# Accumulating the result in DRAM inside the loop, with weighted expert rows in two scatters, instead of combining it at the end

### What is the reference?

```python
xn = _layernorm(x, axis=-1)                      # x: (8, 1024, 256) float32
x = x + attention(xn) + ffn(xn)

# attention: 16 heads of 16, q and k RMS-normalised, window of 64 keys back
invalid = (col > row) | (row - col >= 64)
attn = softmax(where(invalid, -inf, scores) + log(fitness)[..., None])   # a constant per row: drops out
out = (attn @ v) @ wo + bo

# ffn: 8 experts, 2 per token; rows sorted by expert, cut into 8 equal chunks
topk_vals, topk_idx = jax.lax.top_k(xf @ Wr.T, 2)
w = softmax(topk_vals)
sort_idx = argsort(topk_idx.reshape(-1));  rev = sort_idx // 2
chunks = xf[rev].reshape(8, S // 8, 256)         # S = 16384 rows
h = gelu(einsum('ecd,edf->ecf', chunks, W1));  eo = einsum('ecf,efd->ecd', h, W2)
out = zeros((N, 256)).at[rev].add(eo * sw[:, None])
```

### Which lines change?

The result in DRAM begins as a copy of x. In each turn the expert rows, already multiplied by their router weight, are added to it by accumulating indirect DMAs: one pair for the rows that come first of their token's two in the order, one pair for those that come second (in each pair the factor of the other kind is zero, and its target is the row of another unit). A turn's attention tile is added by another accumulating DMA in the following turn. The weights travel as two more columns of the normalised rows. The loop runs through the last tile, and the combining is gone. In the opening the constants are made between groups, the router's products repeat the 8 columns 8 times, and the one-hot blocks have three buffers and no transposed copy.

```diff
-            for g in range(NG):
-                sp.wait_ge(s["xn_low"], g + 1)
-                sp.wait_ge(s["xn_high"], g + 1)
-                sp.dma_start(xn_t[:, g * G4:(g + 1) * G4, :], xn_all[:, g * G4:(g + 1) * G4, :]).then_inc(s["xn_written"], 16)
-
+            for k in range(INIT):
+                sp.dma_start(out_flat[k], x_flat[k]).then_inc(s["out_begun"], 16)
+
+            def store_normed(half):
+                sp.wait_ge(s["xn_high"], (half + 1) * NG // 2)
+                sp.wait_ge(s["weighted"], half + 1)
+                for g in range(half * NG // 2, (half + 1) * NG // 2):
+                    sp.dma_start(xn_t[:, g * G4:(g + 1) * G4, :], xn_all[:, g * G4:(g + 1) * G4, :]).then_inc(s["xn_written"], 16)
+
+            store_normed(0)
...
-            def load_x(t):
-                sp.wait_ge(s["acc_done"], t + 1)
-                sp.dma_start(xres[:, :], xt[:, bass.ds(t, 1), :]).then_inc(s["xres_loaded"], 16)
-
-            with sp.Fori(0, NE - 1) as e:
...
+            with sp.Fori(1, NE) as e:
+                sp.wait_ge(s["w_split"], e * PIECES)
+                for k in range(2):
+                    load_piece(e, k)
+                for k in range(2):
+                    sp.wait_ge(s["w_split"], e * PIECES + k + 1)
+                    load_piece(e, k + 2)
+            sp.wait_ge(s["out_begun"], 16 * INIT)
+            sp.wait_ge(s["first_added"], 16 * US * NT)
+            sp.wait_ge(s["second_added"], 16 * US * NT)
+            sp.wait_ge(s["attn_added"], 16 * NT)
...
+            pool.sem_inc(s["ident_made"], 1)
...
+            CONSTANTS = {2: numbers, 3: lambda: mask_half(0), 4: lambda: mask_half(1), 5: selectors, 6: wide_order}
...
+            def factors(u):
+                wait("xg_loaded", (u + 1) * (16 * US))
+                nc.gpsimd.tensor_tensor(factor.rearrange("p (w n) -> p w n", w=2), xg[:, :, D:ROW].rearrange("p n w -> p w n"),
+                                        second[:, bass.ds(u, 1), :, :].rearrange("p o w n -> p (o w) n"), ALU.mult).then_inc(s["factor_ready"], 1)
+
             gather(0, base0)
             rms_norm(0, base0)
+            pool.wait_ge(s["masks_made"], 1)
+            factors(0)
             wait("gT_ps", 1)
             gather(1, base0)
             base0 += 4
-
-            def expert_rows(u):
-                wait("y_free", u + 1)
-                wait("y_evicted", u + 2)
+            wait("target_made", 1)
+            wait("out_begun", 16 * INIT)
+
+            def next_places(u):
+                nc.gpsimd.tensor_copy(places[:, :], target[:, bass.ds(u, 1), :, :].rearrange("p o w n -> p (o w n)")
+                                      ).then_inc(s["y_free"], 1)
+
+            def add_rows(which, name):
                 for n in range(US):
+                    k = which * US + n
                     nc.gpsimd.indirect_dma_start(
-                        out=expert_out[:, :], out_offset=bass.IndirectOffsetOnAxis(ap=places[:, n:n + 1], axis=0),
-                        in_=ysb[:, n, :], in_offset=None).then_inc(s["y_stored"], 16)
-
-            def next_places(u):
-                if not (isinstance(u, int) and u == 0):
-                    wait("y_stored", u * (16 * US))
-                nc.gpsimd.tensor_copy(places[:, :], place_of[:, bass.ds(u * US, US)]).then_inc(s["y_free"], 1)
-
-            def keys_and_x(t):
-                wait("s_ps", t + 1)
+                        out=out_rows, out_offset=bass.IndirectOffsetOnAxis(ap=places[:, k:k + 1], axis=0),
+                        in_=yab[:, which, n, :], in_offset=None, compute_op=ALU.add).then_inc(s[name], 16)
+
+            def add_attention(t):
+                wait("acc_done", t + 2)
+                nc.gpsimd.dma_start(ot[:, bass.ds(t, 1), :], ao[:, :].unsqueeze(1), accum_op=ALU.add).then_inc(s["attn_added"], 16)
+
+            def turn(i, base, first=False, ahead=2):
+                steps[0] = 0
+                wait("s_ps", i + 1)
                 nc.gpsimd.tensor_copy(kT[:, :, 0:WIN], kT[:, :, P:P + WIN]).then_inc(s["khalo_ready"], 1)
-                wait("xres_loaded", (t + 1) * 16)
-                nc.gpsimd.tensor_tensor(xres[:, :], xres[:, :], bo_b[:, :], ALU.add).then_inc(s["xres_ready"], 1)
-
-            def turn(i, base):
-                steps[0] = 0
-                next_places(i)
-                keys_and_x(i)
-                rms_norm(i + 1, base)
-                stage(i + 2)
-                expert_rows(i)
-                wait("gT_ps", i + 2)
-                gather(i + 2, base)
-
-            turn(0, base0)
-            with pool.Fori(1, MIXED) as i:
+                if not first:
+                    wait("second_added", i * (16 * US))
+                    next_places(i)
+                    add_attention(i - 1)
+                else:
+                    next_places(i)
+                if ahead >= 1:
+                    rms_norm(i + 1, base)
+                if ahead >= 2:
+                    stage(i + 2)
+                if not first:
+                    wait("attn_added", i * 16)
+                wait("y_free", i + 1)
+                wait("y_evicted", i + 2)
+                add_rows(0, "first_added")
+                if ahead >= 1:
+                    factors(i + 1)
+                if ahead >= 2:
+                    wait("gT_ps", i + 2)
+                    gather(i + 2, base)
+                wait("first_added", (i + 1) * (16 * US))
+                add_rows(1, "second_added")
+
+            turn(0, base0, first=True)
+            with pool.Fori(1, NT - 2) as i:
                 turn(i, base0 + i * 3)
-            base0 += MIXED * 3
-            steps[0] = 0
-            for u in range(MIXED, NT):
-                next_places(u)
-                expert_rows(u)
-                if u + 2 < NT:
-                    wait("gT_ps", u + 2)
-                    gather(u + 2, base0)
-
-            def add_scaled(g):
-                wait("scaled", (g + 1) * GT)
-                if g in LAST:
-                    wait("acc_done", min((g + 1) * GT, NT) + 1)
-                nc.gpsimd.tensor_tensor(xn_all[:, g * GT:(g + 1) * GT, :], xn_all[:, g * GT:(g + 1) * GT, :], gath(g)[:, :, 1, :],
-                                        ALU.add).then_inc(s["summed"], 1)
-
-            for t in range(MIXED, NT):
-                gs = list(groups_of(t))
-                keys_and_x(t)
-                for g in gs[:4]:
-                    add_scaled(g)
-                if t + 1 < NT:
-                    rms_norm(t + 1, base0)
-                for g in gs[4:]:
-                    add_scaled(g)
-                if t + 2 < NT:
-                    stage(t + 2)
-            for g in LAST:
-                add_scaled(g)
+            base0 += (NT - 2) * 3
+            turn(NT - 2, base0, ahead=1)
+            turn(NT - 1, base0, ahead=0)
+            wait("second_added", NT * (16 * US))
...
+            add_attention(NT - 1)
...
+            def keep_logits(g):
+                act.wait_ge(s["routed"], g + 1)
+                bank = (FM[:, 0:D], HB[:, 1, 0:D])[g % 2].rearrange("p (n r e) -> p n r e", n=G4, e=NE)
+                copy(logits[:, g * G4:(g + 1) * G4, :], bank[:, :, 0, :]).then_inc(s["logits_kept"], 1)
...
-                if b >= 2:
-                    act.wait_ge(s["perm_mm"], b - 1)
-                copy(unit_low[b % 2], which_unit[b % 2].rearrange("p c j -> p j c"),
-                     scale=twop[:, b // 8:b // 8 + 1]).then_inc(s["perm_scaled"], 1)
...
-            dve.wait_ge(s["const_made"], 1)
...
+            def row_weights(half, base=0):
+                dve.wait_ge(s["gap_exp"], half + 1)
+                n = slice(half * HALF, (half + 1) * HALF)
+                step(V.tensor_scalar(w1[:, n], gap_e[:, n], 1.0, None, ALU.add), base)
+                step(V.reciprocal(w0[:, n], w1[:, n]), base)
+                step(V.tensor_tensor(w1[:, n], w0[:, n], gap_e[:, n], ALU.mult), base)
+                step(V.tensor_tensor(m0[:, n], w0[:, n], w1[:, n], ALU.subtract), base)
+                step(V.tensor_tensor(swap[:, n], swap[:, n], m0[:, n], ALU.mult), base)
+                V.tensor_tensor(xn_all[:, n, D], w1[:, n], swap[:, n], ALU.add)
+                V.tensor_tensor(xn_all[:, n, D + 1], w0[:, n], swap[:, n], ALU.subtract).then_inc(s["weighted"], 1)
...
-                if b >= 2:
-                    dve.wait_ge(s["perm_mm"], b - 1)
-                    dve.wait_ge(s["perm_scaled"], b - 1)
+                if b >= 3:
+                    dve.wait_ge(s["perm_mm"], b - 2)
                 cols = slice(b * 8, b * 8 + 8)
-                V.tensor_tensor(which_row[b % 2], order8, digits[:, 0, cols].unsqueeze(1).to_broadcast([P, P, 8]), ALU.is_equal)
-                V.tensor_tensor(which_unit[b % 2], order8, digits[:, 1, cols].unsqueeze(1).to_broadcast([P, P, 8]),
+                V.tensor_tensor(which_row[b % 3], order8, digits[:, 0, cols].unsqueeze(1).to_broadcast([P, P, 8]), ALU.is_equal)
```

(217 more changed lines are left out.)

280 lines of the change are left out of this document (110 added, 170 removed).

### What does the profiler show before the change?

How to read it: one execution, slowest core, us unless ns; L and a number is a source line. 1 busy time by engine, 2 the same in 40 slices (tenths; PEclk the granted TensorE clock), 3 DMA queues, 4 the chain that set the end, 5 groups by cost and what they waited for, 6 DMA issues and landing times.

```text
span 1607.2 us, 39916 instructions
## 1 busy us (share of the span) xinstructions
PE 1447.1 (90%) x14096; PEld 1328.0 (83%) x14096; DVE 1139.4 (71%) x1959; ACT 1081.9 (67%) x3230; POOL 1001.3 (62%) x956
## 2 busy tenths in 40 slices
PE   6953999999999999999999999999999999987353
PEld 6942999989998999899989999899989998987242
DVE  7464677787778777877787777777877777742667
ACT  4345777777777777777777778777777776742543
POOL 6202566667766777677667677676666667642664
PEclk8555999999999999999999999999999999999655
DMA  9501011211111111111111111011211121101666
GB/s 311 169 5 36 24 33 33 66 53 33 33 59 49 33 32 56 55 33 33 59 59 33 33 57 57 26 33 33 78 33 33 33 85 34 33 30 31 218 211 206
DMA packets 68560, 102.71 MB, mean 64 GB/s; under 512 B 7592, under 2 KB 50096, under 8 KB 68528
## 3 DMA queue, kind: packets, MB, share of 16 engines
q1 hardware_dynamic: 56240, 68.72, 13.4%
q0 software_dynamic: 12288, 33.57, 6.9%
HBM read 68.71 MB, written 33.55 MB: 64 GB/s over the span
## 4 chain that ended last, share of the span: by engine, by line
PE 65%; DVE 10%; issue 9%; POOL 5%; ACT 5%; DMA 5%; DVEq 0%; POOLq 0%; SPq 0%; ACTq 0%
PE ffn_ps L1128 17%; PE hidden_ps L1079 17%; PE attn_ps L981 9%; PE scores_ps L1135 6%; PE attn_ps L1153 3%; ACT scratch L581 3%; DMA xy<-normed_rows,toks 3%; PE scores_ps L1114 2%; DVE nmax L842 2%; PE scores_ps L998 2%; PE hidden_ps L1008 2%; PE hidden_ps L1065 2%; PE scores_ps L1071 1%; PE scores_ps L1142 1%; POOL expert_rows L446 1%
## 5 line engine op out<-in xcount | busy, mean ns | idle before, releaser
L581 ACT ACTIVATE scratch<-scores_ps,nmax 128x128 f32<-128x128 f32 x1024 | 358.2, 405 | 14.3 <-DVE nmax L842 14.1
L411 POOL TENSOR_TENSOR rms<-rms,minus_half 128x32 f32<-128x32 f32 x64 | 349.9, 5467 | 5.4 <-POOL rms L410 0.2
L1079 PE MATMUL hidden_ps<-gTh,w1h 128*128 128x256 f32 x1024 | 309.1, 302 | 1.5 <-issue 1.5
L1128 PE MATMUL ffn_ps<-w2h,hh 128*128 128x256 f32 x1024 | 292.8, 286 | 1.7 <-DVE w2l L769 1.7
L1079 PE MATMUL hidden_ps<-gTl,w1h 128*128 128x256 f32 x1024 | 287.0, 280 | 0.0
L1128 PE MATMUL ffn_ps<-w2h,hl 128*128 128x256 f32 x1024 | 286.9, 280 | 0.0
L1079 PE MATMUL hidden_ps<-gTh,w1l 128*128 128x256 f32 x1024 | 286.8, 280 | 0.0
L1128 PE MATMUL ffn_ps<-w2l,hh 128*128 128x256 f32 x1024 | 286.6, 280 | 0.0
L557 ACT ACTIVATE hf<-hidden_ps 128x512 f32<-128x512 f32 x256 | 152.9, 597 | 157.6 <-PE hidden_ps L1079 150.7
L581 ACT ACTIVATION_READ_ACCUMULATOR scratch<-scores_ps,nmax 128x1 f32 x1024 | 251.1, 245 | 0.0
L1079 PEld LDWEIGHTS hidden_ps<-gTh,w1h 128*128 128x128 f32 x1024 | 193.7, 189 | 13.7 <-issue 13.7
(11 more groups left out here) (185 smaller groups left out, 3322.8 us busy)
## 6 DMA issues: line engine op xcount, KB each, us to landing
raw<-in_L_ffn_W_dram SPq DMA_DIRECT2D x32, 512.0 KB, 4.5
xn_all<-in_L_attn_x_dram SPq DMA_DIRECT2D x16, 512.0 KB, 8.9
normed_rows<-xn_all SPq DMA_DIRECT2D x16, 512.0 KB, 6.6
xres<-in_L_attn_x_dram SPq DMA_DIRECT2D x64, 128.0 KB
side<-expert_rows SPq DMA_DIRECT2D x16, 512.0 KB, 4.9
out_dram<-raw SPq DMA_DIRECT2D x32, 256.0 KB, 2.8
hf<-expert_rows SPq DMA_DIRECT2D x8, 512.0 KB, 4.9
xy<-expert_rows SPq DMA_DIRECT2D x8, 512.0 KB, 4.9
```

The lines of the kernel that those rows point to most:

```text
L411: step(nc.gpsimd.tensor_tensor(rms[:, :], rms[:, :], minus_half[:, :].to_broadcast([P, 2 * H]), ALU.pow), base)
L581: ex = nc.scalar.activation(e_sb[:, u, :], S[:, jj, ag * P:(ag + 1) * P], ACT.Exp, bias=nmax[:, u:u + 1], accum_out=lsum[:, u:u + 1])
L1079: return MM(HB[:, q % 2, (f % 2) * UNIT:(f % 2 + 1) * UNIT], (w1h, w1l, w1h)[k][:, c, f * P:(f + 1) * P], (gTh, gTh, gTl)[k][:, c, :], sta ...
L1128: last = MM(FM[:, n * D:(n + 1) * D], h[:, c, rows], w[:, c, :], start=(c == 0 and k == 0), stop=(c == FCH - 1 and k == 2))
```

### What were the times without the change?

| | before |
|---|---|
| time, median of 3 (us) | 1613.44 (1612.93 to 1614.34) |
| profiled execution: time, span (us) | 1608.98, 1607.2 |
| PE busy | 1447.1 us, 90% |
| DVE busy | 1139.4 us, 71% |
| ACT busy | 1081.9 us, 67% |
| POOL busy | 1001.3 us, 62% |
| HBM read, written | 68.71 MB, 33.55 MB |

### What was predicted before the run?

TensorE set the old loop's pace; GpSimd's closed chain was to set the new turn at 22.1 us. 1613 - 97 (end) - 25 (opening) + 84 (longer turns) = 1575 us, range 1505 to 1655.

### What happened to the run time?

The kernel now needs 10.5% more time.

The kernel after took 1782.97 us (median of 4, 1780.66 to 1785.61), the kernel before beside it 1613.89 us: a ratio of 1.1047, 95% interval 1.1024 to 1.107. The change makes the kernel 10.5% slower. The forecast was faster.

A forecast was written before the change was run, and what follows sets the result against it.

The forecast's parts named there:

- its rest of some 5 us a turn: GpSimd's idle time before the squares in the old loop, about 5 us a turn, claimed to be used up.
- its closed chain: GpSimd's work in a loop turn plus the landing wait, claimed to make turns 22.1 us where 20.7 stood.
- the allowance for weights: In the loop, 0.4 us added to every turn for the longer turns that change the weights.
- squares to the end of the gather: GpSimd's loop work: squares 1.17, DVE's answer 1, power 5.47, scaling and staging 1.8, four indirect DMAs with gaps 6.
- second pair of scatters: In each loop turn, 2.5 us more on GpSimd for the second scatter.
- landing of the last, from the end of its issue: GpSimd's wait, before the next turn's squares, for the second scatter to land; taken as 2.3 us.
- places, attention DMA, up to the squares: In each loop turn, 1.4 us more on GpSimd for places and attention.
- the term for the longer turns: Loop turns growing from 20.7 to 22.1 us, 1.4 us on 60 turns: 84 us lost.
- The end: Last four turns run as ordinary ones, about 90 us instead of 187: 97 us saved.
- The opening: Start of the kernel: no DVE wait for all constants, three permutation buffers, wider router products; may save 25 us.
- The counter-case: Loop: adding reads before writing, landing 4 us, turns 23.4 to 23.8, time about 1670 us; slower given 0.28.

### Why was the prediction wrong?

**The main cause.** The change is slower because GpSimd's own work in one turn, closed by a wait for its last scatter to land, became longer than the turn that TensorE needs. The sequence takes 24.7 us where a turn without weight loads took 20.4. Over the 59 turns between tiles 1 and 60 that, with the longer turns that load weights, costs 271.6 us, nearly three times what the shorter end and opening give back (82.2 and 12.8 us). What shows it: with GpSimd's 5.46 us power operation replaced by a 0.24 us multiply, and every adding DMA kept, the kernel after took 1514.23 us instead of 1782.97; the same edit in the kernel before gave 1594.1 instead of 1613.02. And with all the work kept and only the next tile's squares moved ahead of the wait for the landing, the kernel after took 1661.05 us.

**Naming the limit was right, its size was not.** The prediction said that GpSimd would gain two indirect DMAs, an attention DMA and a wait for the second scatter, that its rest of some 5 us a turn would be used up, and that its closed chain would then set the turn. All of that happened. The 5 us, though, were read from a single turn of the kernel before. From 600 to 1200 us the rest was 105.5 us in 29 turns, 3.6 each: 68.8 before the squares, and this before the copy of the keys (busy us, mean ns, idle before):

```profile
L457 POOL COPY kT<-kT 128x128 f32<-128x128 f32 x29 | 9.3, 322 | 36.7 <-PE scores_ps L1114 36.7
```

The forecast's sum does not use that figure, so nothing in it moves. It priced the sequence at 21.7 us before the allowance for weights. The turn of the trace after, from the squares at 823.24 us:

| piece of the turn (us) | predicted | measured |
|---|---|---|
| squares to the end of the gather | 15.5 | 17.0 |
| second pair of scatters | 2.5 | 3.8 |
| landing of the last, from the end of its issue | 2.3 | 2.55 |
| places, attention DMA, up to the squares | 1.4 | 1.4 |
| sum | 21.7 | 24.7 |

**The step that failed: the adding scatter was priced like a plain one.** The four scatters were taken at the 1.09 us of the plain scatter in the kernel before. They took 1.66 us each, 2.3 us a turn more, which is most of the gap of 3.0. The rest is gaps, slower small steps and 0.25 us of landing. So the term for the longer turns, forecast at 84 us over 60 turns, measured 271.6 us over 59. No row of the kernel before had an adding DMA, so a bound from its nearest row should have been held as a floor, with the margin upward. With adding turned into writing and nothing else changed, the instruction fell to 1.05 us and the kernel to 1564.48 us. The Trainium skill, page "DMA: Bandwidth & Descriptors", section "Anatomy of one DMA — SWDGE (gpsimd) path", calls descriptor generation a small part of a fixed cost of about 2 us per DMA. The trace times the instruction and not that part of it, so it can neither confirm nor refute this. It shows that the issuing side must be counted here: the adding instruction holds GpSimd for 1.66 us per 128 rows, four times a turn, and GpSimd is the engine that runs out. Why adding holds it longer than writing stays open; it goes together with 96 packets more for each scatter.

**The landing.** 2.3 us was forecast, with no row behind it, and 2.55 measured in turns without weight loads, so the size was nearly right there. The turns with weight loads stood in the forecast only as a flat 0.4 us a turn. In them the landing falls together with the loads. SyncE issues two weight loads of 512 KB at 738.88 us, and the last scatter of that turn shows:

```profile
738.18 2.10 POOL L424 DMA_INDIRECT out_dram<-side,places  x1 [0.30 <-issue]
...
745.04 0.19 POOL L418 COPY places<-target 128x4 int32 x1 [4.45 <-DMA out_dram<-side,places]
```

From its start to the copy that its landing released it took 6.9 us instead of 4.1. Two turns at each change of expert are longer, nearly all 27.2 to 28.2 us, and there is no slack to hide them. They bring the mean from 24.7 to 25.5. In the kernel before the same pair took about 23.8 and 21.8. The collision with the loads was read from the trace and not tried by itself. The wait may not simply be dropped: by the Trainium skill, same page, section "Rules for kernel authors", an accumulating DMA must wait for the semaphore of an earlier DMA to the same bytes, since it reads them first and writes them later. No run here shows the reading: the profile counts 52.06 MB read from HBM with adding and with writing alike. What shows is that adding takes longer to land (4.11 us from its start against 2.74 for writing). Lost additions were not provoked. The wait can be filled, though: with the next tile's squares issued ahead of it the kernel took 1661.05 us.

**The end.** The forecast was 97 us less from running the last four tiles as ordinary turns. 82.2 were measured from tile 60 on. The mechanism was right: with the power operation out of both kernels the same stretch took 102.3 us instead of 193.7, 91.4 less. What is missing is that the ordinary turns are 24.7 us long and not 22, and that the last turn has no gather and no next tile's work between its additions, so they stand one after the other. Each waits for the landing of the one before (start us, us, what, idle before and releaser):

```profile
1766.70 1.64 POOL L424 DMA_INDIRECT out_dram<-side,places  x1 [3.17 <-DMA out_dram<-ao]
...
1773.19 1.54 POOL L424 DMA_INDIRECT out_dram<-side,places  x1 [2.99 <-DMA out_dram<-side,places]
...
1779.42 0.91 POOL L430 DMA_DIRECT2D out_dram<-ao  x1 [2.85 <-DMA out_dram<-side,places]
```

**The opening.** The prediction hoped for 25 us and 12.8 came. The granted clock from 40 to 80 us rose from 0.50 (the lower level, 1.2 GHz) to 0.76, a mix of the two levels, but from 80 to 120 us it is 0.54, as before. Which of the wider router, the later constants and the three buffers gave the 12.8 was not tried.

**The counter-case.** The prediction gave slower a chance of 0.28, with the time of about 1670 us, from a landing of 4 us. The direction of that case was right and the reason half right. A landing of 4 us came only when counted from the start of the scatter (4.11), while the sum added it behind the scatter, where 2.55 was measured. What adding made longer above all was the instruction on GpSimd. The time of that case was still 110 us too low, because it too kept the scatter at 1.09 us.

### What carries over to other kernels?

When a change gives an engine more work and makes it wait for its own DMAs, write its turn out instruction by instruction, landings included, and compare the sum with the turn; its rest is all that is free, and each microsecond beyond it is paid again in every turn. If no row shows a kind of DMA (here adding instead of writing), the price of its nearest relative is only a floor. If a wait for a landing must stay, put the engine's independent work behind the issue and ahead of the wait: one moved step was worth 122 us.

### What did the runs show of the hardware?

- An indirect DMA of 128 rows of 1 KB issued by GpSimd held it 1.66 us when adding into DRAM and 1.05 us when writing. From the start of the instruction to the instruction released by its landing it took 4.11 us adding and 2.74 us writing, and 6.9 us adding beside two weight loads of 512 KB.
- With adding and nothing else changed, the queue of GpSimd's DMAs carried 52224 packets instead of 27648 for the same 58.88 MB, 96 more for each of the 256 scatters, and their packets took 25.0% of the DMA engines' time instead of 13.7%.
- GpSimd's power operation on 128x32 float32 elements takes 5.46 us, a multiply of the same shape 0.24 us.
- Small copies that GpSimd runs behind an adding scatter show longer in the profile: the copy of kT 0.86 us, and 0.29 us behind a plain scatter; factor 0.94 and 0.22 us. They begin before the scatter's listed end, so much of that may be overlap and not work.
